# A re-planned order of work: which engine takes the SBUF-only steps of an attention and feed-forward block, and in what sequence

## The chip, the core and the metric

The kernel runs on one core of a Trainium2 chip. A core has five engines that run side by side, each through its own queue in order: TensorE (PE in the profile; its weight loads are PEld), VectorE (DVE), ScalarE (ACT), GpSimd (POOL) and SyncE (SP), which here only issues DMAs. They meet through semaphores. The metric is device time in microseconds; lower is better.

## What is computed

Eight batches of 1024 rows by 256 columns pass through a layer norm, and its result through an attention block and a feed-forward block, whose results are added to the input:

```python
xn = _layernorm(x)
x  = x + attn(xn) + ffn(xn)

# attn: 16 heads of depth 16, no softmax
q, k, v = heads(xn @ Wq + bq), heads(xn @ Wk + bk), heads(xn @ Wv + bv)
q = elu(q) + 1;  k = elu(k) + 1
k = k / sqrt(sum(k * k, -1) + 1e-6)
y = xn + (q @ k.T @ v) @ Wo + bo
attn = layernorm(y) * gamma + beta

# ffn: three blocks of two linear layers; weights are 4-bit codes times scales, plus a low-rank term
h = xn
for blk in range(3):
    y = gelu(layernorm(linear(h, 2 * blk)) * g + b)
    h = linear(y, 2 * blk + 1) + h
```

## The kernel before

One batch is one iteration. `head` does batch 0 together with the one-time work (dequantising and transposing the weights, folding biases), a hardware loop runs `body` for batches 1 to 6, and `tail` does batch 7. In each of the three, every engine has its own hand-laid list of steps, a planner's output that was written out; nothing reorders it at run time. An engine waits at a step until the semaphores of that step are there, and all that is queued behind waits too. The eight PSUM banks are dealt out by the tables HEAD_BANKS, BODY_BANKS and TAIL_BANKS: a use of a bank waits until the one listed before it has been read.

Products are made more exact by splitting each operand into a high part (rounded to fp32r) and a low part (the rest), so one product becomes three. The steps of a batch, with h for a half of its rows (512), j for the feed-forward block, m or p for a chunk of columns or a pair of row tiles:

- Feed-forward: `first_high` and `first_low` (TensorE, L1590 and L1603) make the first linear layer; `ffn_rows` (VectorE, L1006) takes it out of PSUM; `ffn_square` (ScalarE, L664) and `ffn_root` (GpSimd, L446 and L432) make its norm; `normalise` scales the rows (VectorE L1013, ScalarE L670 or GpSimd L453); `turn` (TensorE, L1612) transposes; `gelu` (ScalarE, L678); `g_higher` (VectorE L1032 or ScalarE L683) makes the high part and `g_lower` (L269, VectorE or GpSimd) the low part; `second_high` and `second_low` (TensorE, L1625 and L1633) make the second linear layer; `ffn_residual` (VectorE, L1027) adds the state; `h_higher` (ScalarE L687, VectorE L1036) and `h_lower` (L274, GpSimd or VectorE) split the new state for the next block. In the last block `rows_state`, `rows_high` and `rows_low` stand in place of the second layer, and `finish` (L1131) adds the result to RES.
- Keys: `project_k` (TensorE, L1680), `k_exp` and `k_square` (ScalarE), `k_elu` and `k_sum` (VectorE); then `k_rstd` (VectorE, L1053 to L1069), an inverse root by three Newton rounds in a chain of eleven small operations on 128x128 values, each waiting for the one before; `k_hat` (VectorE, L1075) scales the keys; `add_g` (TensorE, L1690) multiplies them by the rows.
- Queries and the rest of attention: `project_q` (TensorE, L1701), `q_exp`, `q_elu`, `q_higher`, `q_lower` (L279); `make_vk`, `make_m`, `attend` (TensorE); `att_y` (VectorE L1115), `base_xn` (L290), `scale_gamma` (L297), `ln2_root` (GpSimd), `att_result` (VectorE, L1124).
- The next batch: `ln1_statistics` (VectorE, L989) on X as soon as it is loaded, `ln1_root` (GpSimd), `ln1_normalise` (ScalarE, L657), `xt` (TensorE transposes), `xt_lower` (VectorE).

SyncE's list per batch is: load RES (two halves, each after the store of the batch before), load X of the next batch (two halves), store two halves after `finish`. So X of the next batch is asked for after the last store of the batch before.

Before the first weights arrive, `keep_busy` (TensorE, L1742) multiplies constants into a bank that nobody reads:

```python
def head():
    vec_transpose()
    keep_busy()          # six times
    lb_transpose()
    weight_transpose(0)
```

Of the kernel before, what the change touches and what calls it, by code (L numbers as in the profile page):

```python
# [2134 lines left out]
```

## Time and profile before

| | |
|---|---|
| time, median of 3 runs | 632.3 us (632.04 to 633.45) |
| time of the profiled execution | 634.26 us, of which the span of its instructions 632.5 us |
| PE busy | 591.9 us, 94% of the span |
| DVE busy | 546.9 us, 86% |
| ACT busy | 432.0 us, 68% |
| POOL busy | 398.9 us, 63% |
| DMA | 46 GB/s on average |

Busy is the union of an engine's instructions. PE's are pipelined, so that one matmul of 256 columns shows 283 ns and the next may start 120 ns later. Idle time in front of an instruction is put down to what released it. The granted clock of TensorE is given as a share of full speed: 1.00 is 2.4 GHz and 0.50 is 1.2 GHz.

### The profile page before, as it was taken

The numbers are of one execution on the slowest core, as the hardware profiler recorded it, in microseconds if no ns is written. First come the engines' busy times: TensorE is split into PE (matmuls) and PEld (weight loads), VectorE is DVE, ScalarE is ACT, GpSimd is POOL, SyncE is SP. The second block draws the span as 40 slices with busy tenths as digits, with TensorE's granted clock in tenths as the row PEclk, the third lists the DMA queues.
The fourth block names the chain that finished last, engine by engine and source line by source line (L and its number), as shares of the span: only waits on it lengthen the run. The fifth ranks groups of instructions, "written<-read, shape, count | busy, mean of one in ns | idle before, by whom it ended". The sixth has DMA issues, their size and how long they took to land.

```text
span 632.5 us, 12323 instructions
## 1 busy us (share of the span) xinstructions
PE 591.9 (94%) x4003; PEld 541.1 (86%) x4003; DVE 546.9 (86%) x999; ACT 432.0 (68%) x1035; POOL 398.9 (63%) x443
## 2 busy tenths in 40 slices
...
GB/s 256 39 17 118 0 2 26 175 2 2 1 119 80 0 0 0 192 6 0 0 0 199 0 0 0 46 153 0 0 0 120 79 0 0 0 134 2 0 1 67
DMA packets 11463, 29.05 MB, mean 46 GB/s; under 512 B 2592, under 2 KB 4272, under 8 KB 11440
## 3 DMA queue, kind: packets, MB, share of 16 engines
...
q14 instruction: 10, 0.08, 0.0%
...
## 4 chain that ended last, share of the span: by engine, by line
PE 40%; DVE 31%; issue 14%; POOL 8%; ACT 5%; DMA 1%; DVEq 1%; ACTq 0%; POOLq 0%
PE bank L1690 11%; PE bank L1590 5%; POOL hTl L274 4%; DVE hT L1027 4%; PE bank L1701 4%; DVE gl L269 3%; PE bank L1734 3%; DVE RES L1124 3%; DVE gh L1032 3%; PE bank L1680 3%; ACT fw L678 3%; DVE ss L1047 2%; PE bank L1612 2%; DVE RES L1131 2%; DVE guess_off L1062 2%
## 5 line engine op out<-in xcount | busy, mean ns | idle before, releaser
L274 POOL TENSOR_TENSOR hTl<-hT,hTh 128x512 fp32r<-128x512 f32 x56 | 76.2, 1376 | 53.1 <-ACT hTh L687 51.5
L664 ACT ACTIVATE gl<-yb 128x256 fp32r<-128x256 f32 x192 | 77.8, 407 | 41.6 <-DVE yb L1006 41.2
L1690 PE MATMUL bank<-K,XN 128*128 128x256 f32 x256 | 68.5, 429 | 19.3 <-DVE K L1075 19.3
L446 POOL TENSOR_TENSOR vef<-msf,eps_ffn 128x4 f32<-128x4 f32 x48 | 15.4, 320 | 112.8 <-ACT gl L664 112.8
L1690 PEld LDWEIGHTS bank<-K,XN 128*128 128x128 f32 x256 | 55.2, 219 | 30.5 <-DVE K L1075 21.2
L678 ACT ACTIVATE fw<-bank,vec 128x512 f32<-128x512 f32 x96 | 71.1, 775 | 10.7 <-PE bank L1612 10.5
L1006 DVE TENSOR_TENSOR yb<-bank,b1r 128x512 f32<-128x512 f32 x96 | 62.3, 680 | 13.6 <-PE bank L1603 13.3
L1032 DVE TENSOR_SCALAR gh<-fw 128x512 fp32r<-128x512 f32 x72 | 42.6, 597 | 31.8 <-ACT fw L678 31.8
L269 POOL TENSOR_TENSOR gl<-fw,gh 128x512 fp32r<-128x512 f32 x32 | 48.3, 1509 | 29.2 <-DVE gh L1032 21.6
L1590 PE MATMUL bank<-WTl,hTh 128*128 128x256 f32 x256 | 63.3, 283 | 0.0
L1590 PE MATMUL bank<-WTh,hTh 128*128 128x256 f32 x256 | 63.2, 282 | 0.0
L269 DVE TENSOR_TENSOR gl<-fw,gh 128x512 fp32r<-128x512 f32 x64 | 62.6, 987 | 0.4
L432 POOL TENSOR_TENSOR rsf<-vef,neghalf 128x4 f32<-128x4 f32 x48 | 52.2, 1087 | 3.8
L1612 PE MATMUL bank<-ident,yb 128*128 128x128 f32 x384 | 50.9, 272 | 0.1
L432 POOL TENSOR_TENSOR rs<-ve,neghalf 128x2 f32<-128x2 f32 (+1 forms) x48 | 40.6, 845 | 15.9 <-DVE ve L997 13.4
L1590 PEld LDWEIGHTS bank<-WTl,hTh 128*128 128x128 f32 x256 | 48.7, 190 | 1.3 <-issue 0.2
L1590 PEld LDWEIGHTS bank<-WTh,hTh 128*128 128x128 f32 x256 | 48.7, 190 | 1.1
L687 ACT ACTIVATE hTh<-hT 128x512 fp32r<-128x512 f32 x56 | 34.4, 631 | 20.3 <-DVE hT L1027 19.9
L696 ACT ACTIVATE E<-bank,neg 128x512 f32<-128x512 f32 x32 | 21.2, 685 | 37.5 <-PE bank L1680 37.4
L1612 PEld LDWEIGHTS bank<-ident,yb 128*128 128x128 f32 x384 | 43.9, 140 | 2.3 <-issue 0.3
L453 POOL TENSOR_TENSOR yb<-yb,rsf 128x512 f32<-128x512 f32 x40 | 42.7, 1067 | 3.1
L290 POOL TENSOR_TENSOR XNB<-XN,bo_r 128x512 f32<-128x512 f32 x32 | 44.5, 1399 | 0.0
...
## 6 DMA issues: line engine op xcount, KB each, us to landing
...
```

What stands on the lines that cost most here:

```text
L269: engine.tensor_tensor(gl[:, h, m, :], fw[:, h, m, :], gh[:, h, m, :].bitcast(F32), ALU.subtract).then_inc(g_low[h][m], 1)
L274: engine.tensor_tensor(hTl[m][:, half(h)], hT[m][:, half(h)], hTh[m][:, half(h)].bitcast(F32), ALU.subtract).then_inc(h_low[h][m], 1)
L290: engine.tensor_tensor(XNB[:, 2 * p:2 * p + 2, :], XN[:, 2 * p:2 * p + 2, :], bo_r[:].unsqueeze(1).broadcast_to([P, 2, D]), ALU.add).then_ ...
L432: return pool.tensor_tensor(dst, var, neghalf[:, 0:n], ALU.pow)
L453: pool.tensor_tensor(rows, rows, rsf[:, h, 2 * p:2 * p + 2].unsqueeze(2).broadcast_to([P, 2, D]), ALU.mult).then_inc(xhat_ready[h], 1)
L664: act.activation(gl[:, h, p, t % 2 * D:(t % 2 + 1) * D], yb[:, h, t, :], ACT.Square, scale=1.0 / DEPTH, accum_out=msf[:, h, t:t + 1]).then ...
L678: act.activation(fw[:, h, m, :], bank[n][:], ACT.Gelu, bias=lnb[:, m, j:j + 1], scale=lng[:, m, j:j + 1]).then_inc(g_ready[h], 1)
L1006: dve.tensor_tensor(yb[:, h, 2 * p:2 * p + 2, :], bank[n][:].rearrange("p (t d) -> p t d", t=2), b1r[:, j, :].unsqueeze(1).broadcast_to([P ...
L1032: dve.tensor_scalar(gh[:, h, m, :], fw[:, h, m, :], 1.0, 0.0, ALU.mult, ALU.add).then_inc(g_high[h][m], 1)
L1590: pe.matmul(bank[n][:, t * D:(t + 1) * D], high[:, tile], w[:, 2 * j, k, :], start=(k == 0 and t == 0 and w is WTl), stop=False, skip_grou ...
L1612: ins = pe.transpose(bank[n][:, t * P:(t + 1) * P], yb[:, h, t, m * P:(m + 1) * P], ident[:])
L1690: ins = pe.matmul(bank[n][:, c * D:(c + 1) * D], XN[:, t, c * P:(c + 1) * P], K[:, t, :], start=(t == 0 and c == 0), stop=(t == NT - 1), s ...
```

## The change

All four lists are laid out anew, in head, body and tail, and so are the bank tables. Each step still computes what it did. What differs, apart from the order, is which engine takes a step. In one batch:

| step | before | after |
|---|---|---|
| `h_lower`, 8 in a batch | GpSimd 7, VectorE 1 | GpSimd 2, VectorE 6 |
| `q_lower`, 4 | GpSimd 2, VectorE 2 | VectorE 4 |
| `base_xn`, 4 | GpSimd 4 | GpSimd 2, VectorE 2 |
| `scale_gamma`, 4 | GpSimd 3, VectorE 1 | GpSimd 1, VectorE 3 |
| `g_lower`, 12 | GpSimd 4, VectorE 8 | GpSimd 5, VectorE 7 |
| `normalise`, 12 | GpSimd 5, ScalarE 3, VectorE 4 | GpSimd 3, ScalarE 5, VectorE 4 |
| `g_higher`, 12 | VectorE 9, ScalarE 3 | VectorE 5, ScalarE 7 |
| `h_higher`, 8 | ScalarE 7, VectorE 1 | ScalarE 5, VectorE 3 |
| table loads of ScalarE | 4 | 6 (8 in the tail) |

In the head `keep_busy` runs twice instead of six times, and first of all. `k_rstd` and the first three `k_hat` now stand in VectorE's list ahead of `ffn_residual(1, 0)`, and the first `add_g` on TensorE behind `second_low(1, 0)`. `ln1_statistics(i + 1, 0)` moves from behind the last `k_hat` to a place ahead of `k_elu(2)`. SyncE's list stays. Body lists, with the second halves of three of them cut:

```diff
@@ bank tables (one line of each as an example; the three tables are rewritten)
 BODY_BANKS = [
-    [("f", 0, 0, 0), ("t", 0, 0, 1), ("s", 0, 0, 1), ("t", 1, 1, 0), ("s", 1, 1, 1), ("r", 0)],
...
+    [("f", 0, 0, 0), ("f", 1, 0, 0), ("s", 0, 0, 0), ("f", 0, 1, 0), ("t", 0, 1, 1), ("s", 0, 1, 1),
+     ("f", 0, 2, 0), ("f", 1, 2, 0), ("r", 0)],
...
-IDLE_BANK = 7
+IDLE_BANK = 0
@@ GpSimd, body
 def body(i):
+    ffn_root(i, 0, 0)
+    g_lower(pool, i, 0, 0, 1)
+    base_xn(pool, i, 3, BODY)
+    ffn_root(i, 1, 0)
+    normalise(i, 1, 0, 1)
+    h_lower(pool, i, 0, 0, 1)
+    ln1_root(i + 1, 0)
+    g_lower(pool, i, 1, 0, 0)
+    g_lower(pool, i, 1, 0, 1)
+    ffn_root(i, 0, 1)
     base_xn(pool, i, 0, BODY)
-    ffn_root(i, 0, 0)
-    normalise(i, 0, 0, 1)
-    ffn_root(i, 1, 0)
-    normalise(i, 1, 0, 0)
-    q_lower(pool, i, 0, 0)
-    g_lower(pool, i, 0, 0, 1)
-    q_lower(pool, i, 0, 1)
-    g_lower(pool, i, 1, 0, 1)
-    h_lower(pool, i, 0, 0, 0)
-    h_lower(pool, i, 0, 0, 1)
-    h_lower(pool, i, 1, 0, 1)
-    h_lower(pool, i, 1, 0, 0)
-    ffn_root(i, 0, 1)
-    normalise(i, 0, 1, 0)
-    base_xn(pool, i, 3, BODY)
-    base_xn(pool, i, 1, BODY)
     ffn_root(i, 1, 1)
-    normalise(i, 1, 1, 1)
-    g_lower(pool, i, 0, 1, 1)
-    ln1_root(i + 1, 0)
+    normalise(i, 1, 1, 0)
     ln1_root(i + 1, 1)
-    base_xn(pool, i, 2, BODY)
-    h_lower(pool, i, 0, 1, 0)
-    h_lower(pool, i, 0, 1, 1)
+    g_lower(pool, i, 1, 1, 0)
+    ffn_root(i, 0, 2)
     h_lower(pool, i, 1, 1, 1)
-    ffn_root(i, 0, 2)
     ln2_root(i, 0)
-    scale_gamma(pool, i, 0, BODY)
     ln2_root(i, 1)
+    g_lower(pool, i, 0, 2, 1)
     ffn_root(i, 1, 2)
     normalise(i, 1, 2, 1)
-    g_lower(pool, i, 0, 2, 0)
-    scale_gamma(pool, i, 2, BODY)
     ln2_root(i, 2)
     ln2_root(i, 3)
     scale_gamma(pool, i, 3, BODY)
@@ ScalarE, body, first half
     ffn_square(i, 0, 0, 0)
     ffn_square(i, 0, 0, 1)
     k_square(i, 0)
-    ffn_square(i, 1, 0, 1)
-    ffn_square(i, 1, 0, 0)
-    q_exp(i, 0, 0, BODY)
     k_exp(i, 1, BODY)
-    q_exp(i, 0, 1, BODY)
+    k_exp(i, 2, BODY)
     act.preload_act_table(ACT.Gelu)
     gelu(i, 0, 0, 0, BODY)
     gelu(i, 0, 0, 1, BODY)
+    ffn_square(i, 1, 0, 1)
     k_square(i, 1)
+    ffn_square(i, 1, 0, 0)
+    act.preload_act_table(ACT.Exp)
+    k_exp(i, 3, BODY)
+    k_square(i, 2)
+    h_higher(i, 0, 0, 0)
+    h_higher(i, 0, 0, 1)
+    q_exp(i, 0, 0, BODY)
+    k_square(i, 3)
+    normalise(i, 1, 0, 0)
+    q_exp(i, 0, 1, BODY)
+    act.preload_act_table(ACT.Gelu)
     gelu(i, 1, 0, 0, BODY)
+    g_higher(i, 1, 0, 0)
     gelu(i, 1, 0, 1, BODY)
-    act.preload_act_table(ACT.Exp)
-    k_exp(i, 2, BODY)
-    k_exp(i, 3, BODY)
-    h_higher(i, 0, 0, 0)
-    k_square(i, 2)
-    h_higher(i, 0, 0, 1)
-    k_square(i, 3)
-    h_higher(i, 1, 0, 0)
-    h_higher(i, 1, 0, 1)
+    g_higher(i, 1, 0, 1)
     ffn_square(i, 0, 1, 0)
     ffn_square(i, 0, 1, 1)
-    q_exp(i, 1, 0, BODY)
+    q_higher(i, 0, 0)
     normalise(i, 0, 1, 1)
-    q_exp(i, 1, 1, BODY)
-    act.preload_act_table(ACT.Gelu)
+    normalise(i, 0, 1, 0)
+    h_higher(i, 1, 0, 1)
     gelu(i, 0, 1, 0, BODY)
-    ffn_square(i, 1, 1, 1)
-    ffn_square(i, 1, 1, 0)
     g_higher(i, 0, 1, 0)
     gelu(i, 0, 1, 1, BODY)
-    normalise(i, 1, 1, 0)
-    q_higher(i, 1, 0)
-    g_higher(i, 0, 1, 1)
+    act.preload_act_table(ACT.Exp)
+    q_exp(i, 1, 0, BODY)
+    ffn_square(i, 1, 1, 0)
+    ffn_square(i, 1, 1, 1)
+    ln1_normalise(i + 1, 0, BODY)
+    h_higher(i, 0, 1, 0)
...
@@ VectorE, body, first half
 def body(i):
     ffn_rows(i, 0, 0, 0, BODY)
     ffn_rows(i, 0, 0, 1, BODY)
+    base_xn(dve, i, 1, BODY)
+    base_xn(dve, i, 2, BODY)
     k_elu(i, 0, BODY)
+    k_sum(i, 0)
+    normalise(i, 0, 0, 1)
+    normalise(i, 0, 0, 0)
+    k_elu(i, 1, BODY)
+    ffn_rows(i, 1, 0, 0, BODY)
     ffn_rows(i, 1, 0, 1, BODY)
-    ffn_rows(i, 1, 0, 0, BODY)
-    normalise(i, 0, 0, 0)
-    k_sum(i, 0)
-    q_elu(i, 0, 0, BODY)
-    q_higher(i, 0, 0)
-    q_elu(i, 0, 1, BODY)
-    k_elu(i, 1, BODY)
-    normalise(i, 1, 0, 1)
     g_higher(i, 0, 0, 0)
-    q_higher(i, 0, 1)
     g_higher(i, 0, 0, 1)
     g_lower(dve, i, 0, 0, 0)
+    ln1_statistics(i + 1, 0)
+    k_elu(i, 2, BODY)
     k_sum(i, 1)
-    g_higher(i, 1, 0, 0)
-    g_lower(dve, i, 1, 0, 0)
-    g_higher(i, 1, 0, 1)
     ffn_residual(i, 0, 0, 0, BODY)
-    k_elu(i, 2, BODY)
     ffn_residual(i, 0, 0, 1, BODY)
+    ln1_mean_var(i + 1, 0)
     k_elu(i, 3, BODY)
+    h_lower(dve, i, 0, 0, 0)
     k_sum(i, 2)
+    q_elu(i, 0, 0, BODY)
+    k_sum(i, 3)
+    ffn_rows(i, 0, 1, 1, BODY)
+    ffn_rows(i, 0, 1, 0, BODY)
+    k_rstd(i)
+    k_hat(i, 0)
+    k_hat(i, 1)
+    k_hat(i, 2)
     ffn_residual(i, 1, 0, 0, BODY)
     ffn_residual(i, 1, 0, 1, BODY)
-    k_sum(i, 3)
-    ffn_rows(i, 0, 1, 0, BODY)
-    ffn_rows(i, 0, 1, 1, BODY)
-    k_rstd(i)
-    k_hat(i, 0)
+    q_elu(i, 0, 1, BODY)
+    h_higher(i, 1, 0, 0)
+    q_higher(i, 0, 1)
+    h_lower(dve, i, 1, 0, 0)
+    h_lower(dve, i, 1, 0, 1)
+    ln1_statistics(i + 1, 1)
+    g_higher(i, 0, 1, 1)
+    q_lower(dve, i, 0, 0)
+    ffn_rows(i, 1, 1, 0, BODY)
+    g_lower(dve, i, 0, 1, 1)
     ffn_rows(i, 1, 1, 1, BODY)
-    k_hat(i, 1)
-    ffn_rows(i, 1, 1, 0, BODY)
-    k_hat(i, 2)
+    q_lower(dve, i, 0, 1)
+    g_lower(dve, i, 0, 1, 0)
     k_hat(i, 3)
-    ln1_statistics(i + 1, 0)
     q_elu(i, 1, 0, BODY)
-    ln1_mean_var(i + 1, 0)
-    q_elu(i, 1, 1, BODY)
-    ln1_statistics(i + 1, 1)
-    ln1_mean_var(i + 1, 1)
-    g_lower(dve, i, 0, 1, 0)
-    g_higher(i, 1, 1, 0)
-    g_higher(i, 1, 1, 1)
...
@@ TensorE, head
 def head():
-    vec_transpose()
     keep_busy()
     keep_busy()
-    keep_busy()
-    keep_busy()
-    keep_busy()
-    keep_busy()
+    vec_transpose()
     lb_transpose()
     weight_transpose(0)
     xt(0, 0, 0, None)
     xt(0, 0, 1, None)
     weight_transpose(1)
     qk_sums()
+    bias_rows(0)
+    first_high(0, 0, 0, 0, HEAD)
     v_sums()
-    first_high(0, 0, 0, 0, HEAD)
-    bias_rows(0)
     first_high(0, 0, 0, 1, HEAD)
     first_low(0, 0, 0, 1, HEAD)
+    first_low(0, 0, 0, 0, HEAD)
     xt(0, 1, 0, None)
     xt(0, 1, 1, None)
     weight_transpose(2)
-    first_low(0, 0, 0, 0, HEAD)
     weight_transpose(3)
     weight_transpose(4)
     first_high(0, 1, 0, 0, HEAD)
     first_high(0, 1, 0, 1, HEAD)
     first_low(0, 1, 0, 1, HEAD)
+    project_k(0, 0, HEAD)
...
@@ TensorE, body, first half
 def body(i):
     first_high(i, 0, 0, 0, BODY)
     first_high(i, 0, 0, 1, BODY)
-    first_low(i, 0, 0, 1, BODY)
     first_low(i, 0, 0, 0, BODY)
     project_k(i, 0, BODY)
+    first_low(i, 0, 0, 1, BODY)
+    project_k(i, 1, BODY)
+    project_k(i, 2, BODY)
     first_high(i, 1, 0, 0, BODY)
     first_high(i, 1, 0, 1, BODY)
+    first_low(i, 1, 0, 1, BODY)
     first_low(i, 1, 0, 0, BODY)
-    first_low(i, 1, 0, 1, BODY)
-    project_q(i, 0, 0, BODY)
-    project_k(i, 1, BODY)
-    project_q(i, 0, 1, BODY)
     turn(i, 0, 0, 0, BODY)
-    project_k(i, 2, BODY)
     turn(i, 0, 0, 1, BODY)
     project_k(i, 3, BODY)
-    turn(i, 1, 0, 0, BODY)
-    turn(i, 1, 0, 1, BODY)
     second_high(i, 0, 0, 0, BODY)
     second_high(i, 0, 0, 1, BODY)
     second_low(i, 0, 0, BODY)
+    project_q(i, 0, 0, BODY)
+    project_q(i, 0, 1, BODY)
+    first_high(i, 0, 1, 0, BODY)
+    first_high(i, 0, 1, 1, BODY)
+    first_low(i, 0, 1, 1, BODY)
+    first_low(i, 0, 1, 0, BODY)
+    turn(i, 1, 0, 0, BODY)
+    project_q(i, 1, 0, BODY)
+    turn(i, 1, 0, 1, BODY)
+    project_q(i, 1, 1, BODY)
     second_high(i, 1, 0, 0, BODY)
     second_high(i, 1, 0, 1, BODY)
     second_low(i, 1, 0, BODY)
-    first_high(i, 0, 1, 0, BODY)
-    first_high(i, 0, 1, 1, BODY)
-    first_low(i, 0, 1, 0, BODY)
-    first_low(i, 0, 1, 1, BODY)
+    add_g(i, 0, BODY)
+    add_g(i, 1, BODY)
+    turn(i, 0, 1, 0, BODY)
     first_high(i, 1, 1, 0, BODY)
-    project_q(i, 1, 0, BODY)
+    turn(i, 0, 1, 1, BODY)
     first_high(i, 1, 1, 1, BODY)
     first_low(i, 1, 1, 1, BODY)
-    project_q(i, 1, 1, BODY)
     first_low(i, 1, 1, 0, BODY)
-    turn(i, 0, 1, 1, BODY)
-    turn(i, 0, 1, 0, BODY)
-    add_g(i, 0, BODY)
-    add_g(i, 1, BODY)
+    second_high(i, 0, 1, 0, BODY)
     add_g(i, 2, BODY)
-    second_high(i, 0, 1, 0, BODY)
+    second_high(i, 0, 1, 1, BODY)
+    second_low(i, 0, 1, BODY)
...
```

## Rows read from the trace of the kernel before

**Rows 1.** Stretches: length; PE, PEld, DVE, ACT, POOL busy (instructions); PE clock, DMA

```profile
0.00:25.00 25.00, 16.25 (x89) 13.10 (x89) 9.89 (x38) 7.80 (x14) 9.81 (x33) 1.00 0.65 186
...
106.00:179.40 73.40, 69.62 (x486) 64.29 (x485) 66.07 (x122) 53.31 (x128) 47.76 (x51) 1.00 0.13 44
179.40:254.90 75.50, 71.37 (x487) 65.54 (x486) 67.00 (x119) 53.36 (x129) 48.78 (x52) 0.98 0.12 42
...
330.00:405.00 75.00, 71.26 (x485) 65.42 (x485) 66.44 (x120) 53.34 (x128) 47.87 (x52) 0.98 0.12 42
...
555.30:632.50 77.20, 69.48 (x469) 63.76 (x468) 64.58 (x104) 43.67 (x111) 44.66 (x45) 0.97 0.12 42
```

**Rows 2.** Who waited for whom on PE, 330 to 405 us: total, times, longest

```profile
PE bank L1690 <- DVE K L1075: 2.7, 1, 2.7
PE bank L1590 <- DVE RES L1131: 0.5, 1, 0.5
```

**Rows 3.** VectorE's timeline, Newton chain: start, us, instruction

```profile
356.42 0.42 DVE L1053 TENSOR_SCALAR sse<-ss 128x128 f32<-128x128 f32 x1
...
359.10 0.29 DVE L1060 TENSOR_TENSOR guess_sq<-guess 128x128 f32<-128x128 f32 x1
359.43 1.12 DVE L1062 SCALAR_TENSOR_TENSOR guess_off<-guess_sq,sse 128x128 f32<-128x128 f32 x1
...
361.87 1.23 DVE L1060 TENSOR_TENSOR guess_sq<-guess 128x128 f32<-128x128 f32 x1
...
363.79 0.69 DVE L1075 TENSOR_TENSOR K<-K,rk 128x512 f32<-128x512 f32 x1
364.40 0.68 DVE L1006 TENSOR_TENSOR yb<-bank,b1r 128x512 f32<-128x512 f32 x1
```

**Rows 4.** GpSimd's timeline over the same stretch

```profile
359.36 1.04 POOL L453 TENSOR_TENSOR yb<-yb,rsf 128x512 f32<-128x512 f32 x1
360.36 2.60 POOL L290 TENSOR_TENSOR XNB<-XN,bo_r 128x512 f32<-128x512 f32 x2
```

**Rows 5.** PE alone in two stretches: us, PE busy (matmuls), clock, DMA

```profile
364.50:367.90 3.40, 3.37 (x8) 0.50 0.00 0
...
140.90:144.30 3.40, 3.39 (x16) 1.00 0.01 2
```

**Rows 6.** Groups of VectorE's instructions, 330 to 405 us: busy, mean ns | idle

```profile
L269 DVE TENSOR_TENSOR gl<-fw,gh 128x512 fp32r<-128x512 f32 x8 | 8.0, 1008 | 0.0
...
L297 DVE TENSOR_TENSOR Y<-Y,gamma_r 128x512 f32<-128x512 f32 x1 | 0.7, 674 | 0.0
```

**Rows 7.** Groups of ScalarE's instructions over the whole span

```profile
L683 ACT ACTIVATE gh<-fw 128x512 fp32r<-128x512 f32 x24 | 14.8, 619 | 0.0
...
L847 ACT ACT_TABLE_LOAD x6 | 7.7, 1283 | 0.1
```

**Rows 8.** PE's timeline, one half's second layer, then the next step

```profile
349.49 0.63 PE L1625 MATMUL bank<-gh,WTl 128*128 128x512 f32 x2
...
352.31 0.28 PE L1590 MATMUL bank<-WTl,hTh 128*128 128x256 f32 x1
```

**Rows 9.** VectorE's timeline: the last step of a batch

```profile
334.02 0.67 DVE L1131 TENSOR_TENSOR RES<-bank,RES 128x512 f32<-128x512 f32 x1
```

**Rows 10.** SyncE's timeline: the loads of X for the next batch

```profile
338.32 0.92 SPq L303 DMA_DIRECT2D X<-in_L_attn_x_dram  x2
```

**Rows 11.** The same two loads, 330 to 405 us: us from issue to landing

```profile
DMA to landing us min/median/max: 5.9/6.2/6.6
```

**Rows 12.** PE's timeline in the head

```profile
8.86 7.56 PE L1742 MATMUL bank<-mean_w,ident 128*128 128x128 f32 x48
```

**Rows 13.** GpSimd's timeline in the head: the first weight's scaling

```profile
10.21 1.06 POOL L470 TENSOR_TENSOR XNB<-XNB,hT 128x512 f32<-128x512 f32 x1
```

**Rows 14.** PE alone in two stretches of the head

```profile
8.90:12.90 4.00, 4.00 (x20) 1.00 1.07 294
12.90:16.20 3.30, 3.30 (x31) 1.00 1.07 376
```

More of the change, by code:

```diff
@@ L807, in head @@
                 ffn_square(0, 1, 1, 0)
[L808 to L819 removed]
+                q_exp(0, 1, 1, HEAD)
@@ new lines, in head @@
+                h_higher(0, 0, 1, 0)
+                g_copy(0, HEAD)
+                xt_high(1, 0, 0, HEAD)
+                xt_full(1, 0, 0, HEAD)
+                act.preload_act_table(ACT.Gelu)
+                gelu(0, 1, 1, 0, HEAD)
+                g_higher(0, 1, 1, 0)
+                gelu(0, 1, 1, 1, HEAD)
+                m_copy(0, HEAD)
+                g_higher(0, 1, 1, 1)
+                ffn_square(0, 0, 2, 1)
+                q_higher(0, 1, 1)
+                ffn_square(0, 0, 2, 0)
@@ L956, in tail @@
-                gelu(i, 0, 1, 1, TAIL)
-                normalise(i, 1, 1, 0)
-                g_higher(i, 0, 1, 1)
+                ffn_square(i, 1, 1, 1)
                 g_copy(i, TAIL)
+                h_higher(i, 0, 1, 0)
+                act.preload_act_table(ACT.Exp)
+                q_exp(i, 1, 1, TAIL)
+                m_copy(i, TAIL)
+                act.preload_act_table(ACT.Gelu)
                 gelu(i, 1, 1, 0, TAIL)
                 gelu(i, 1, 1, 1, TAIL)
-                h_higher(i, 0, 1, 0)
@@ L1291, in head @@
-                k_sum(0, 2)
+                g_higher(0, 0, 0, 0)
+                weights_low(5)
+                g_lower(dve, 0, 0, 0, 0)
+                k_sum(0, 1)
+                ffn_rows(0, 1, 0, 0, HEAD)
+                g_higher(0, 0, 0, 1)
+                ln1_statistics(1, 0)
+                q_elu(0, 0, 0, HEAD)
+                k_elu(0, 2, HEAD)
+                ln1_mean_var(1, 0)
+                ffn_residual(0, 0, 0, 0, HEAD)
+                k_elu(0, 3, HEAD)
+                ffn_residual(0, 0, 0, 1, HEAD)
@@ L1297, in head @@
-                k_rstd(0)
-                k_hat(0, 0)
-                ffn_rows(0, 1, 1, 1, HEAD)
-                k_hat(0, 1)
-                ffn_rows(0, 1, 1, 0, HEAD)
-                k_hat(0, 2)
+                bias_row(2)
+                h_lower(dve, 0, 1, 0, 1)
+                h_higher(0, 1, 0, 0)
+                ln1_statistics(1, 1)
+                q_lower(dve, 0, 0, 0)
+                h_lower(dve, 0, 1, 0, 0)
+                k_hat(0, 2)
+                centre_out()
+                ffn_rows(0, 1, 1, 0, HEAD)
@@ L1303, in head @@
+                ffn_rows(0, 1, 1, 1, HEAD)
+                g_higher(0, 0, 1, 1)
+                g_lower(dve, 0, 0, 1, 0)
+                g_lower(dve, 0, 0, 1, 1)
+                q_higher(0, 0, 1)
+                k_hat(0, 3)
+                q_lower(dve, 0, 0, 1)
+                ffn_residual(0, 0, 1, 0, HEAD)
+                ffn_residual(0, 0, 1, 1, HEAD)
                 q_elu(0, 1, 0, HEAD)
                 q_elu(0, 1, 1, HEAD)
-                k_hat(0, 3)
-                ln1_statistics(1, 0)
```

733 lines of the change are left out of this document (356 added, 377 removed), and 58 rows, old and new, of tables (BODY_BANKS, HEAD_BANKS, TAIL_BANKS).

## The prediction, made before the changed kernel ran

> **What bounds the kernel now.** I read the stretches first, cut at the first matmul of each batch. Head and batch 0 take 106.0 us, batch 1 takes 73.4, the five batches from 179.4 to 555.3 take 375.9 together (75.2 each), the tail 77.2 [rows 1]. In the typical batch from 330 to 405 us PE is busy for 71.26 of 75.0 us, DVE for 66.44, ACT for 53.34, POOL for 47.87. TensorE sets the pace, and VectorE is close behind.
>
> The waits on PE come second. Of its 3.74 us without work 2.7 are one wait, that of `add_g` for the first `k_hat`, and 0.5 are `first_high(1, 0)` waiting for the last `finish` of the batch before [rows 2]; with the rest, 1.05 us are not `add_g`'s. VectorE's timeline says why `k_hat` is late. `k_rstd` lasts from 356.42 to 363.79. An uncaught step of it takes 0.29 us, the next starts 0.33 after it; three steps in a row, from 359.43 to 363.10, take 3.67 us in place of 0.99 [rows 3]. Over just that time GpSimd runs a row scaling and two `base_xn` [rows 4]: each caught step ends when the GpSimd operation under way has ended, and the next is caught by the next. The 2.68 us lost are PE's wait of 2.7.
>
> Third, the clock. After that wait PE makes 8 matmuls in 3.4 us at a clock of 0.50 (1.2 GHz); in batch 1 it makes 16 in 3.4 us at 1.00 [rows 5]. The half rate costs 1.7 us a batch, and accounts for 75.2 against 73.4 [rows 1]. Without waits and at full clock a batch lasts 75.0 - 3.74 - 1.7 = **69.6 us**. No order of the same matmuls goes below that.
>
> **GpSimd and VectorE.** GpSimd loses 13 operations per batch and gains one `g_lower`. At 1.30 us each, as two `base_xn` in a row take [rows 4], it falls by 12 x 1.30 = 15.6 to about 32 us, two thirds of now. VectorE gains 10 operations with two SBUF inputs on balance at 0.674 uncaught [rows 6], 6.7 us, and loses two copies, for which I take off 0.7 (bounds: nothing, and 1.3 at a two-input step's price). What it loses now by being caught is at least 5.4 us a batch: 8 x (1.008 - 0.674) = 2.7 in `g_lower` [rows 6], 2.7 in `k_rstd` [rows 3]. So it comes to 66.44 + 6.7 - 0.7 = 72.4 us caught as often as now, 67.0 never caught, and 70.6 if the catches fall as GpSimd's time does, which I take. VectorE gets nearly as tight as TensorE and covers nothing any more.
>
> The rows show a caught step that ends with GpSimd's operation [rows 3, 4]. The Trainium skill, page SBUF — State Buffer, section Who interferes with whom, states it as a lock held for the whole instruction while the second engine is fully blocked; the caught steps agree. Its page Perfetto Trace Analysis, section Optimizing Scalar/DVE Operations, says of these two engines that "offloading operations between those two might not help": by that the moved operations bring nothing, and VectorE stays at 72.4, the second rival below.
>
> **ScalarE** gains 4 copies of `g_higher`, loses 2 of `h_higher`, gains 4 row scalings and 2 table loads: at most 6 x 0.62 + 2 x 1.28 = 6.3 us [rows 7], so some 60 of 73. I cost it at nothing: PE and VectorE run beside it. Without that cover it costs at its places, two loads that each stand just ahead of a `gelu` or a `q_exp`.
>
> **The middle of the batch.** Up to `add_g(0)` VectorE now has, from the first `ffn_rows(0, 1)` on: two `ffn_rows` at 0.61 from start to start [rows 3], the chain uncaught, 7.37 - 2.68 = 4.69, and a `k_hat`, 0.69: 6.6 us. TensorE has over that time the last `first_low(0, 1)`, two `turn`, two `project_q` and the second layer of half 1. That layer's 12 matmuls of 512 columns take 2.82 us [rows 8], the 12 of two `project_q` as much; 8 transposes at 0.11, as products of 128 columns come [rows 14], 0.9; four matmuls of half the width 0.5: 7.0 us. So uncaught the wait is gone with 0.4 to spare, and each caught step adds 2.68 / 3 = 0.9. GpSimd has here, by its new list, a root of the next batch's norm, two `g_lower` and `ffn_root(0, 1)`; the two `g_lower` are free only when ScalarE has made the two copies ahead of them, which falls into the chain. I take two caught steps: 1.8 - 0.4 = **1.4 us** (bounds: 0 with none, 3.2 with four).
>
> Behind `k_hat(0)` VectorE has two more `k_hat`, two `ffn_residual`, a `q_elu` and the copy of `h_higher(1, 0, 0)`, six steps, 3.7 us, and `first_high(1, 1, 0)` waits for that copy. TensorE has two `add_g` in the meantime, 16 records, 3.4 us [rows 5], and a `turn`, 0.4: even, so I add nothing.
>
> **X.** `ln1_statistics(i + 1, 0)` now stands ahead of `k_elu(2)`, and behind it wait `k_sum(1)` and `ffn_residual(0, 0)`, and so `first_high(0, 1)` on PE. The last `finish` ends at 334.69 [rows 9], X is asked for at 338.32 [rows 10] behind a store and two loads of RES on SP's queue, and lands 5.9 to 6.6 us later [rows 11]: 9.5 to 10.2 after the `finish`. The new list has ten steps at 0.61 and six shorter ones between the two, 6.1 to 9.8 us. VectorE waits 0 to 4.1 us there where it now never does; its own waits for the norm's root fill part, and I take 0.7.
>
> The other 1.05 us of waits I leave as they are. Batch: 69.6 + 1.05 + 1.4 + 0.7 = **72.75 us**, without the half rate, as the wait is half of now.
>
> **The head.** `keep_busy` holds PE from 8.86 to 16.42 [rows 12], while the first scaled weight is ready at 11.27 [rows 13]; out of the way, up to 5.2 us come free. Two things take back: PE runs at 20 records per 4.0 us at first and at 31 per 3.3 us later [rows 14], the half rate, and with `keep_busy` done early the transposes may meet it: up to 4 us at half rate, 2.0. In batch 0 the wait for X counts too, 0.7. Sum -2.5 (bounds 0 and -5.2).
>
> **The sum.** Five batches 5 x 72.75 - 375.9 = -12.1; batch 1 -0.6; head -2.5; the tail loses the half rate and half of its wait, -3.0. That is -18.2: a span of 614.3 for 632.5, 616.1 for the profiled execution's 634.26, and **614.1 us** against the median of 632.3.
>
> **Rivals.** (1) The plan holds in full: at most one caught step, no wait for X. Batches of 70.2 to 71.2, five of them -25 to -20, batch 1 -3, head -3, tail -4.5: 597 to 602, say **600**. For it: the 0.4 to spare. Against: VectorE at 70.6. (2) The change doesn't do what it says: VectorE is caught as often, is busy 72.4 and waits for 2.6 (8.6 now): 75.0. Five batches -1, batch 1 +1.6, head -2.5: **630**. For it: more two-input steps, and either engine can be caught. Against: GpSimd runs a third less. (3) Slower: the chain, now ahead of `ffn_residual(1, 0)`, is caught in five steps; PE waits 4.1 us at `add_g(0)`, the clock falls as now, and half 1 is late with it. 69.6 + 1.05 + 4.1 + 0.7 + 1.7 = 77.15: five batches +9.9, batch 1 +3, head -2.5, tail +2, **644**. It decides from the fourth caught step: three with the half rate give 75.4, as now. For it: the chain's eleven small steps each start anew. Against: only three are caught now, with GpSimd busier.
>
> **Chances.** Forecast (605 to 625) 0.48, rival 1 0.20, rival 2 0.16 (half of it within 0.2%), rival 3 0.16. 0.2%, 1.3 us, is about what a measurement of this kernel can tell from no change. Faster 0.76, same 0.08, slower 0.16. The range runs from 600 to 634: it leaves out the lower half of rival 1 and most of rival 3.
>
> **What would show it.** Right: POOL near 32 us a batch, DVE at 69 to 71; PE's wait for `k_hat` at 1 to 2 us with two long steps in the chain; clock 1.00 in every batch; the first `first_high` near 22 us. Wrong: a wait of DVE at L989 for the load of X over 2 us, a wait of PE for `h_higher` or `gelu` in place of `k_hat`, or the half rate after a short wait.

## The result and the profile after

The changed kernel takes 615.12 us (median of 4 runs, 612.56 to 618.27) beside 632.88 for the kernel before: a ratio of 0.9722 (95% interval 0.9694 to 0.9751), faster. The forecast was 614.1. The profiled execution took 613.55 us, its span 611.5, where the forecast's sum had 616.1 and 614.3. Total and direction were right; by stages the forecast was less good.

| stretch | before [rows 1] | after | change | forecast |
|---|---|---|---|---|
| head and batch 0 | 106.0 us | 104.6 | -1.4 | -2.5 |
| batch 1 | 73.4 | 71.6 | -1.8 | -0.6 |
| five batches | 375.9 | 358.3 | -17.6 | -12.1 |
| tail | 77.2 | 77.0 | -0.2 | -3.0 |
| span | 632.5 | 611.5 | -21.0 | -18.2 |

The windows of the changed kernel, with the columns of [rows 1]; the last row is a typical batch:

```profile
0.00:21.30 21.30, 14.17 (x57) 11.14 (x58) 10.59 (x36) 6.77 (x12) 10.74 (x34) 0.84 0.76 218
21.30:104.60 83.30, 79.43 (x545) 72.01 (x544) 77.71 (x156) 64.67 (x151) 38.95 (x46) 1.00 0.08 27
104.60:176.20 71.60, 69.29 (x486) 64.23 (x485) 66.09 (x127) 58.50 (x138) 33.64 (x41) 1.00 0.14 45
176.20:534.50 358.30, 347.74 (x2423) 321.03 (x2422) 329.40 (x635) 290.27 (x681) 168.17 (x196) 1.00 0.13 44
534.50:611.50 77.00, 70.56 (x470) 63.97 (x468) 64.64 (x111) 52.85 (x123) 30.82 (x34) 0.97 0.12 42
...
319.55:391.20 71.65, 69.32 (x486) 64.25 (x485) 66.28 (x127) 58.09 (x137) 33.71 (x40) 1.00 0.12 44
```

GpSimd fell from 47.87 us a batch to 33.71 (forecast 32), ScalarE rose to 58.1 (at most 60). VectorE, which took ten two-input steps more, is as busy as before, 66.28 for 66.44 (forecast 70.6). The clock is 1.00 in all six batches of the loop. Who waited for whom, in the view of [rows 2]: first PE over the five batches from 176.2 us, then VectorE over the same, then PE in batch 0:

```profile
PE bank L1697 <- DVE K L1058: 8.0, 5, 2.3
PE bank L1597 <- ACT hTh L650: 1.5, 2, 0.8
PE bank L1597 <- DVE hTh L1019: 0.9, 2, 0.5
...
DVE st L972 <- DMA X<-in_L_attn_x_dram: 2.5, 2, 1.3
...
PE bank L1779 <- DVE yb L989: 2.0, 1, 2.0
PE bank L1708 <- DVE K L1025: 1.7, 1, 1.7
```

PE's wait for `k_hat` is still there, 2.3 us in three of the five batches; the wait for the last `finish` [rows 2] and the smaller ones are gone. Two batches wait otherwise: VectorE stands 1.25 us for X, PE then 0.75 for `h_higher`, 0.57 for `k_hat` and 0.47 for the next `h_higher`, and the batch is as long.

VectorE's timeline in the typical batch answers to [rows 3]:

```profile
336.90 0.67 DVE L980 TENSOR_SCALAR ve<-mv 128x4 f32<-128x4 f32 x1
...
338.08 1.45 DVE L273 TENSOR_TENSOR hTl<-hT,hTh 128x512 fp32r<-128x512 f32 x1
...
341.24 1.27 DVE L989 TENSOR_TENSOR yb<-bank,b1r 128x512 f32<-128x512 f32 x2
342.43 0.21 DVE L1036 TENSOR_SCALAR sse<-ss 128x128 f32<-128x128 f32 x1
342.68 0.23 DVE L1039 TENSOR_SCALAR guess<-sse 128x128 int32<-128x128 int32 x1
...
343.27 1.27 DVE L1045 SCALAR_TENSOR_TENSOR guess_off<-guess_sq,sse 128x128 f32<-128x128 f32 x1
...
344.90 1.27 DVE L1043 TENSOR_TENSOR guess_sq<-guess 128x128 f32<-128x128 f32 x1
...
346.85 0.29 DVE L1043 TENSOR_TENSOR guess_sq<-guess 128x128 f32<-128x128 f32 x1
347.18 0.29 DVE L1045 SCALAR_TENSOR_TENSOR guess_off<-guess_sq,sse 128x128 f32<-128x128 f32 x1
...
347.83 2.84 DVE L1058 TENSOR_TENSOR K<-K,rk 128x512 f32<-128x512 f32 x3
```

and GpSimd's, over the same stretch, to [rows 4]:

```profile
336.50 1.04 POOL L452 TENSOR_TENSOR yb<-yb,rsf 128x512 f32<-128x512 f32 x1
337.68 1.30 POOL L273 TENSOR_TENSOR hTl<-hT,hTh 128x512 fp32r<-128x512 f32 x1
...
343.03 1.36 POOL L268 TENSOR_TENSOR gl<-fw,gh 128x512 fp32r<-128x512 f32 x1 [2.07 <-ACT gh L646]
344.62 1.40 POOL L268 TENSOR_TENSOR gl<-fw,gh 128x512 fp32r<-128x512 f32 x1 [0.23 <-ACT gh L646]
...
346.63 1.05 POOL L431 TENSOR_TENSOR rsf<-vef,neghalf 128x4 f32<-128x4 f32 x1
347.66 1.26 POOL L289 TENSOR_TENSOR XNB<-XN,bo_r 128x512 f32<-128x512 f32 x1
```

Two steps of the chain are caught, by the two `g_lower` that the forecast named: 1.27 us each, ending 0.15 after GpSimd's operation. But `sse` now takes 0.21 and the first guess 0.23, where `sse` took 0.42 in [rows 3] and the guess behind it ran from 356.87 to 358.09, 1.21 us: these two had been caught as well. And the first `k_hat` is caught by `base_xn`: three take 2.84 us.

PE's timeline in the head answers to [rows 12]:

```profile
3.62 3.41 PE L1749 MATMUL bank<-mean_w,ident 128*128 128x128 f32 x16 [3.62 <-POOL head_mask L425]
...
11.28 1.09 PE L1819 MATMUL bank<-ident,XNB 128*128 128x128 f32 x4 [2.42 <-POOL XNB L469]
...
21.31 0.28 PE L1597 MATMUL bank<-WTl,xTh 128*128 128x256 f32 x1
```

The first scaled weight is no longer kept waiting by `keep_busy`: PE waits for it, 2.42 us, and the first `first_high` starts at 21.31 us, where it stood at 25.02.

### The profile page after: what moved, and what is told of

The parts are those of the page before. It is cut to its first block, busy times and chain, and to the rows that moved or that the text cites. A ratio compares the mean times of both kernels' runs of the same rounds, so it can differ in the third digit from the quotient of the medians.

```text
span 611.5 us, 12347 instructions
## 1 busy us (share of the span) xinstructions
PE 581.2 (95%) x3971; PEld 532.4 (87%) x3971; DVE 548.4 (90%) x1063; ACT 473.1 (77%) x1101; POOL 282.3 (46%) x347
## 4 chain that ended last, share of the span: by engine, by line
PE 58%; DVE 24%; issue 7%; DMA 5%; POOL 3%; ACT 1%; DVEq 1%; SPq 0%; POOLq 0%
PE bank L1597 10%; PE bank L1697 8%; PE bank L1741 5%; PE bank L1610 5%; PE bank L1632 5%; DMA X<-in_L_attn_x_dram 4%; PE bank L1619 4%; PE bank L1687 4%; PE bank L1662 3%; PE bank L1640 3%; DVE guess_off L1045 2%; DVE hT L1010 2%; DVE guess_sq L1043 2%; PE bank L1577 2%; DVE K L1058 2%
## 5 line engine op out<-in xcount | busy, mean ns | idle before, releaser
L268 POOL TENSOR_TENSOR gl<-fw,gh 128x512 fp32r<-128x512 f32 x40 | 55.9, 1399 | 76.0 <-DVE gh L1015 50.9
L641 ACT ACTIVATE fw<-bank,vec 128x512 f32<-128x512 f32 x96 | 72.3, 775 | 23.6 <-PE bank L1619 22.8
L1697 PE MATMUL bank<-K,XN 128*128 128x256 f32 x256 | 61.2, 388 | 12.6 <-DVE K L1058 12.6
L1597 PE MATMUL bank<-WTl,hTh 128*128 128x256 f32 x256 | 66.5, 295 | 2.5 <-ACT hTh L650 1.5
L1697 PEld LDWEIGHTS bank<-K,XN 128*128 128x128 f32 x256 | 48.5, 193 | 22.6 <-DVE K L1058 15.7
L431 POOL TENSOR_TENSOR rs<-ve,neghalf 128x2 f32<-128x2 f32 (+1 forms) x48 | 48.4, 1007 | 29.5 <-DVE ve L980 27.0
L1597 PEld LDWEIGHTS bank<-WTh,hTh 128*128 128x128 f32 x256 | 48.8, 191 | 0.2
L633 ACT ACTIVATE yb<-yb,rsf 128x256 f32<-128x256 f32 x80 | 35.3, 497 | 13.9 <-POOL rsf L431 13.9
L1632 PE MATMUL bank<-gh,WTl 128*128 128x512 f32 x128 | 43.0, 417 | 0.0
L268 DVE TENSOR_TENSOR gl<-fw,gh 128x512 fp32r<-128x512 f32 x56 | 38.9, 700 | 3.9 <-ACT gh L646 3.7
L650 ACT ACTIVATE hTh<-hT 128x512 fp32r<-128x512 f32 x40 | 24.4, 626 | 22.5 <-DVE hT L1010 22.4
L659 ACT ACTIVATE E<-bank,neg 128x512 f32<-128x512 f32 x32 | 21.8, 684 | 24.5 <-PE bank L1687 19.0
L1632 PE MATMUL bank<-gh,WTh 128*128 128x512 f32 x128 | 40.3, 396 | 0.0
L1610 PE MATMUL bank<-WTh,hTl 128*128 128x256 f32 x256 | 39.9, 291 | 0.2
```

Source lines behind the costliest of these rows:

```text
L268: engine.tensor_tensor(gl[:, h, m, :], fw[:, h, m, :], gh[:, h, m, :].bitcast(F32), ALU.subtract).then_inc(g_low[h][m], 1)
L431: return pool.tensor_tensor(dst, var, neghalf[:, 0:n], ALU.pow)
L633: ins = act.activation(yb[:, h, t, :], yb[:, h, t, :], ACT.Copy, scale=rsf[:, h, t:t + 1])
L641: act.activation(fw[:, h, m, :], bank[n][:], ACT.Gelu, bias=lnb[:, m, j:j + 1], scale=lng[:, m, j:j + 1]).then_inc(g_ready[h], 1)
L1597: pe.matmul(bank[n][:, t * D:(t + 1) * D], high[:, tile], w[:, 2 * j, k, :], start=(k == 0 and t == 0 and w is WTl), stop=False, skip_grou ...
L1610: ins = pe.matmul(bank[n][:, t * D:(t + 1) * D], low[:, tile], WTh[:, 2 * j, k, :], start=False, stop=(k == NC - 1), skip_group_check=True)
```

## The experiments

Two questions had to be told apart. Does GpSimd's operation beside the chain make `k_hat` late (the lock), or is the chain late by its length and start? And does the gain come from GpSimd's work going to other engines, or only from where its operations stand?

**b_move_base: the kernel before, two GpSimd steps moved.**

```diff
 def body(i):                          # GpSimd
     normalise(i, 0, 1, 0)
-    base_xn(pool, i, 3, BODY)
-    base_xn(pool, i, 1, BODY)
     ffn_root(i, 1, 1)
...
     base_xn(pool, i, 2, BODY)
+    base_xn(pool, i, 1, BODY)
+    base_xn(pool, i, 3, BODY)
```

> The kernel before, with one thing of the new plan alone: in the loop over batches two base_xn leave the place in GpSimd's order beside the Newton chain (behind normalise(0, 1, 0)) for one behind base_xn(2), where GpSimd has 3.5 us idle. Theory (the lock): the two caught steps that ended with these two operations fall away, about 1.9 us; one step under normalise stays caught. PE's wait for k_hat goes from 2.7 to 0.5 to 1.0 us, the half rate behind it goes too (1.7 us), so a batch comes to 71.3 to 72.0 us and the whole kernel to 610 to 617 us: nearly the gain of the whole change from two moved lines. Rival (the chain is late by its own length and its late start; the catches only coincide): the wait stays near 2.7, the batch at 75, the time at 630 to 634. Second rival (the catch moves on to other steps that matter as much): chain short, but PE waits as long elsewhere, time 625 to 632.

Measured: 624.25 us, ratio 0.9851 (0.9808 to 0.9893). PE's waits from 326.5 to 399.7 us:

```profile
PE bank L1570 <- ACT XN L657: 1.8, 1, 1.8
PE bank L1590 <- DVE RES L1131: 0.8, 1, 0.8
PE bank L1690 <- DVE K L1075: 0.8, 1, 0.8
```

The wait for `k_hat` falls from 2.7 to 0.77 and the half rate goes from the loop, as the lock has it; a chain that was late by itself would have left both. But the time lies above the 610 to 617 us that were expected, near the second rival's 625 to 632: a batch lasts 73.2 us, as PE now waits 1.76 for the next batch's XN.

**a_move_base: the changed kernel, one GpSimd step moved, in the loop and in the tail.**

```diff
 def body(i), tail(i):                 # GpSimd
     ffn_root(i, 0, 1)
-    base_xn(pool, i, 0, ...)          # in the tail: three steps earlier, ahead of two g_lower
     ffn_root(i, 1, 1)
     normalise(i, 1, 1, 0)
+    base_xn(pool, i, 0, ...)
```

> The changed kernel, with base_xn(0) in the loop and in the tail moved from its place between ffn_root(0, 1) and ffn_root(1, 1) to one behind normalise(1, 1, 0), where GpSimd is idle. It now catches the first k_hat in the loop (1639 ns in place of 679) and one Newton step in the tail. Theory: the wait of PE for the first k_hat goes from 2.27 to 1.3 us in the loop, a batch from 71.66 to 70.7, and in the tail from 2.38 to 1.4, without the half rate there; six batches 5.8 and the tail 1 to 2.5 less, in all 605 to 608 us against 613.5 of the profiled execution. Rival (VectorE is the bound by then, its work only shifts): the wait at add_g shrinks, but another of about 1 us appears behind it for h_higher or the residual; batch 71.4 to 71.7, time 611 to 615.

Measured: 633.66 us, ratio 1.0002 (0.9976 to 1.0028): the whole gain is lost by one step moved. The wait for `k_hat` does shrink as forecast, to 0.58 to 1.34 in the loop; in the tail it is 1.40, the clock stays at 1.00, and the tail takes 74.6 us for 77.0. The loss has another place. PE's waits from 330.6 to 406 us, and then ScalarE's timeline:

```profile
PE bank L1577 <- ACT XN L620: 3.0, 1, 3.0
PE bank L1697 <- DVE K L1058: 1.3, 1, 1.3
```

```profile
374.14 2.07 ACT L620 ACTIVATE XN<-X,sh,rs 128x256 f32<-128x256 f32 x4 [4.23 <-POOL XNB L289]
```

ScalarE may overwrite XN only when `base_xn` has read it. Its new place is 42 us into the batch in place of 28; ScalarE stood idle for 4.23 us, PE for 2.99, and the half rate followed in every batch (75.2 to 76.4 us). Neither theory had this reader, and the time lies outside both of their ranges. It explains b_move_base too, where ScalarE waits for the same reader:

```profile
ACT XN L657 <- POOL XNB L290: 4.0, 1, 4.0
```

Both moves were made again with XN in mind.

**b_move_base2.** `base_xn(1)` goes behind `normalise(i, 1, 1, 1)`, `base_xn(3)` stays behind `base_xn(2)`.

> b_move_base took the wait for k_hat from 2.7 to 0.77 and the half rate away, but PE then waited 1.76 us for the next batch's XN, which ScalarE may only overwrite once base_xn has read it, and 0.35 more at the batch's start. So the two base_xn go to places of their own: base_xn(1) directly behind normalise(1, 1, 1), base_xn(3) behind base_xn(2). If the reader of XN was the cause, the wait of 1.76 goes, and a batch falls from 73.19 to 71.4 to 72.0 us: 613 to 618 us in all. If it was not (X or ScalarE itself is late), the wait stays and the time is 623 to 626.

Measured: 613.68 us, ratio 0.9681 (0.9665 to 0.9698). The five batches from 178.2 us, and VectorE's timeline:

```profile
178.20:536.60 358.40, 348.28 (x2422) 321.49 (x2422) 326.52 (x596) 266.46 (x640) 244.18 (x255) 1.00 0.13 44
```

```profile
348.54 0.41 DVE L1053 TENSOR_SCALAR sse<-ss 128x128 f32<-128x128 f32 x1
348.99 1.22 DVE L1056 TENSOR_SCALAR guess<-sse 128x128 int32<-128x128 int32 x1
...
351.55 1.12 DVE L1062 SCALAR_TENSOR_TENSOR guess_off<-guess_sq,sse 128x128 f32<-128x128 f32 x1
```

XN's wait is gone. The five batches take 358.4 us, as in the changed kernel (358.3), with GpSimd still at 48.8 a batch. So in the loop the move of work between engines is not needed for the gain: two steps out of the chain's way bring as much. What the moves between engines bring by themselves, in the old order, no run shows. The one step that is still caught late in the chain is the one under `normalise`; `sse` and the guess stay caught, under `h_lower`.

**a_move_base2.** `base_xn(i, 0)` goes behind `ln1_root(i + 1, 0)` in the loop, ahead of the chain; in the tail it stands as in a_move_base.

> a_move_base shortened the wait for k_hat as the lock would have it (2.27 to 1.33 in the loop, 2.38 to 1.40 and no half rate in the tail), but base_xn(0) behind normalise(1, 1, 0) held the next batch's XN, and PE waited 2.99 us for it, with the half rate behind. Now base_xn(0) goes ahead of the chain instead, behind ln1_root(1, 0), where GpSimd is idle for 2 us, and in the tail, which has no next batch, it stays behind normalise(1, 1, 0). If the lock and the reader of XN are the two causes: no wait for XN, the wait for k_hat 0.6 to 1.4, a batch of 70.7 to 71.6, the tail 74.6 for 77.0: 604 to 611 us. If VectorE is the bound by then, the batch stays at 71.65, and only the tail gains: 611 to 613.

Measured: 607.99 us, ratio 0.9596 (0.9578 to 0.9614). Windows of the five batches and of the tail:

```profile
175.30:531.50 356.20, 347.38 (x2422) 321.08 (x2421) 326.67 (x635) 290.18 (x681) 168.15 (x196) 1.00 0.13 44
531.50:606.10 74.60, 69.17 (x470) 62.74 (x468) 64.95 (x111) 52.78 (x123) 30.57 (x34) 1.00 0.13 43
```

Four of the six loop batches last 70.7 us and wait 1.3 for `k_hat`, 0.96 less, one caught step. The other two wait for X and last 71.8 and 72.3.

**a_dose2: more GpSimd work beside the chain.**

```diff
     g_lower(pool, i, 1, 0, 1)
+    base_again(pool, i, 0)            # XNB <- XN + bo_r once more
+    base_again(pool, i, 1)
     ffn_root(i, 0, 1)
     base_xn(pool, i, 0, BODY)
```

> The changed kernel with two more base_xn of the same rows on GpSimd behind the two g_lower of half 1 in the loop (the same result is written again): a dose of GpSimd work beside the second half of the Newton chain. Theory: each operation catches one more step, so four steps of the chain are caught; PE's wait goes from 2.27 to 3.3 to 4.3 us, the clock falls to 0.50 behind it again as in the kernel before (1.7 us), and a batch lasts 74.3 to 75.5 us: 630 to 638 us in all, the price of my third rival. If only the wait grows and the clock stays: 72.7 to 73.6, 620 to 626. Rival (GpSimd's work beside the chain costs nothing by itself): batch 71.7, 613 to 616.

Measured: 627.51 us, ratio 0.9919 (0.9891 to 0.9948). VectorE's and GpSimd's timelines:

```profile
347.74 1.27 DVE L1058 SCALAR_TENSOR_TENSOR guess_off<-guess_sq,sse 128x128 f32<-128x128 f32 x1
...
349.37 1.27 DVE L1056 TENSOR_TENSOR guess_sq<-guess 128x128 f32<-128x128 f32 x1
350.67 1.27 DVE L1058 SCALAR_TENSOR_TENSOR guess_off<-guess_sq,sse 128x128 f32<-128x128 f32 x1
351.98 1.30 DVE L1062 SCALAR_TENSOR_TENSOR guess<-guess_off,guess 128x128 f32<-128x128 f32 x1
```

```profile
350.45 2.68 POOL L299 TENSOR_TENSOR XNB<-XN,bo_r 128x512 f32<-128x512 f32 x2
```

Each operation catches one step, four in all. PE waits 3.3 us (2.56 in the batches that wait for X). The half rate is back in five of the six batches of the loop; the six last 73.4 to 75.4 us. The mechanism is that of the third rival; the total lies 2.5 us under the expected range, as three batches wait less and one keeps its clock.

**a_newton_pool2: the Newton rounds on GpSimd.** As a_move_base2, with the loop of `k_rstd` on GpSimd, four operations a round, and, in head and loop, both `g_lower(1, 0, *)` on VectorE.

> a_move_base2, and the Newton steps on GpSimd itself in all stages, behind base_xn(0) in the loop (GpSimd waits there today); sse, the first guess and the halved sse stay on VectorE, ahead of the two ffn_rows; g_lower(1, 0, 0) and (1, 0, 1) go from GpSimd to VectorE in the head and the loop. Each of the three rounds is four two-input operations. Theory (the chain is late by the lock): the engine that catches the chain runs it. Twelve steps at 0.28 from start to start, as mr and sh of the norm's root take, are 3.4 us, up to 5.5 if VectorE's steps catch some of them (vef goes from 198 to 335 and 640 so today); k_hat is ready at about PE's arrival, the wait at add_g is 0 to 0.7, and a batch lasts 69.4 to 70.4 us: 597 to 606 us in all. VectorE falls from 66 to about 62 us a batch. Rival (each step costs as much on GpSimd as rsf or rs do, 0.7 to 1.3): the chain takes 9 us or more, PE waits 4 or more, batch 74 and up, 630 or more.

Measured: 626.96 us, ratio 0.9908 (0.9882 to 0.9934). GpSimd's timeline:

```profile
344.53 0.40 POOL L470 TENSOR_TENSOR guess_sq<-guess 128x128 f32<-128x128 f32 x1 [0.56 <-DVE half_sse L1060]
345.01 0.46 POOL L472 TENSOR_TENSOR guess_off<-guess_sq,half_sse 128x128 f32<-128x128 f32 x1
345.55 0.96 POOL L474 TENSOR_TENSOR guess_off<-guess_off,half 128x128 f32<-128x128 f32 x1
346.58 0.79 POOL L478 TENSOR_TENSOR guess<-guess_off,guess 128x128 f32<-128x128 f32 x1
```

A miss, by a size. The 0.28 us a step came from operations on 128x4; on 128x128 a step takes 0.40 to 0.47, about 0.5 from start to start, and two are drawn out by VectorE's steps. The chain lasts 6.9 us where 3.4 to 5.5 were expected, and PE waits 2.7 to 3.2 in the loop where 0 to 0.7 were.

**The head.** a_keep_busy_as_before is the changed kernel with

```diff
-    keep_busy()                       # twice
     vec_transpose()
+    keep_busy()                       # six times
```

and b_keep_busy_early the kernel before with the reverse.

> The changed kernel with keep_busy as in the kernel before: six times behind vec_transpose, in place of twice ahead of it. Theory (keep_busy holds PE while the first scaled weights wait, my head term): the first transposes of the weights start at about 16 us in place of 11, and the first first_high moves from 21.3 to 24.5 to 26.0; batch 0 stays at 82 to 83.5; in all 3 to 4.5 us more than the changed kernel, 616 to 619. Rival (the earlier first_high comes from v_sums, which the new order puts behind it, 2 us of PE, and the start is bound by the loads): the first first_high stays within 1 us of 21.3.

> The kernel before with keep_busy alone as in the changed kernel, twice and ahead of vec_transpose. Theory: the first first_high moves from 25.0 to 21 to 23 us (up to 5.2 earlier, less up to 2 for transposes at half rate), the rest of the head and batch 0 as before (81.0): 629 to 632 us. Rival (v_sums, which stays ahead of the first first_high here, carried the gain): first_high at 24 to 25, 633.

Measured: b_keep_busy_early takes 631.20 us, ratio 0.9955 (0.9940 to 0.9970); its first `first_high` stands at 21.72 us for 25.02 in the kernel before. a_keep_busy_as_before moves it from 21.31 to 23.69 us, between its theory (24.5 to 26.0) and its rival (within 1 us of 21.3); its times (612.91 to 621.73, median 619.58, ratio 0.9766, 0.9749 to 0.9784) spread too far to size this by the total. Its PE, in the head:

```profile
8.58 7.19 PE L1749 MATMUL bank<-mean_w,ident 128*128 128x128 f32 x48
```

So `keep_busy` on the path costs 2.4 to 3.3 us in these pairs. They are single executions: the traces of other runs with the same heads have the first `first_high` at 25.0 to 26.0 us (the old head), 20.8 to 21.7 (the old head with `keep_busy` early) and 20.1 to 21.3 (the new head), so that such a difference is good to about 1 us. Of the 1.3 us that are left with `keep_busy` as before (25.02 to 23.69), the order explains 0.6: v_sums, 1.69 us of PE, goes behind the first `first_high`, and `bias_rows(0)`, 1.10 us, ahead of it. The other 0.7 is within that spread.

**Both kernels mended.** b_three_moves is b_move_base2 with `keep_busy` early and, in the tail, `base_xn(0)` and `base_xn(1)` behind `normalise(i, 1, 1, 1)`. a_best is a_move_base2 with `base_xn(0, 3)` of the head behind `normalise(0, 1, 1, 0)` and the statistics of batch 1's first half behind `k_elu(0, 3)`.

> The kernel before with three moves and nothing else of the plan: base_xn(1) and base_xn(3) in the loop as in b_move_base2, base_xn(0) and base_xn(1) in the tail behind normalise(1, 1, 1), keep_busy early as in b_keep_busy_early. If the stages add up: loop as in b_move_base2 (71.7 us a batch), the tail from 77.2 to 73.5 to 74.5 (its wait for k_hat from 2.77 to about 0.8, no half rate), the head 0 to 4 us less: 606 to 611 us, as fast as or faster than the changed kernel. If the tail's wait comes back at another place: 611 to 614.

> a_move_base2, with batch 0 mended in the same way: base_xn(3) in the head goes behind normalise(1, 1, 0), off the chain's last step (one caught step, 0.96 us of the wait of 2.0 at bias_rows(2)), and the statistics of the next batch go behind k_elu(3), so that no k_elu waits behind the load of X (0.7 to 1.7 us of PE's wait at project_q). If both hold, batch 0 falls from 83.8 to 81.5 to 82.5 us, and the time to 605 to 607. If the X wait only moves to the Newton chain, which now stands behind the statistics, batch 0 stays at 83 or more and the time at 608.

Measured: b_three_moves 608.48 us, ratio 0.9595 (0.9582 to 0.9609); a_best 605.62, ratio 0.9547 (0.9534 to 0.9560), the fastest here. The tail of b_three_moves, then three windows of a_best:

```profile
532.80:606.50 73.70, 67.88 (x470) 62.58 (x468) 62.97 (x104) 43.66 (x111) 44.94 (x45) 0.99 0.13 44
```

```profile
20.00:102.10 82.10, 79.16 (x545) 72.10 (x544) 77.64 (x156) 64.85 (x151) 40.27 (x47) 1.00 0.08 27
...
174.30:529.10 354.80, 347.09 (x2423) 321.03 (x2422) 327.01 (x635) 290.14 (x681) 168.03 (x196) 1.00 0.13 44
529.10:603.70 74.60, 69.12 (x470) 62.70 (x468) 64.96 (x111) 52.75 (x123) 30.59 (x34) 1.00 0.13 43
```

Three moves in the old plan beat the whole new one by 6.6 us. In a_best's batch 0 the wait behind the chain fell from 2.0 to 1.4 us, and VectorE no longer waits for X; but the statistics now stand ahead of a `ffn_residual`, and PE waits 1.5 us for that at a `first_high`, where it had waited 1.7 for `k_elu`.

## Why the prediction was right, and where it was not

**Right.** The bound, the place and the cause: PE sets the pace, the chain under GpSimd's operations makes it wait, the half rate follows. b_move_base and a_dose2 show it from both sides, less and more. The two caught steps and the two `g_lower` that catch them came as forecast, the clock of the loop too, and `keep_busy` as the head's cost.

**Closer in the total than in its parts.** Against the forecast the five batches gave 5.5 us more and batch 1 1.2 more, head and batch 0 1.1 less and the tail 2.8 less, and these errors partly cancel. A batch of 71.65 us is nearer to the first rival's 70.2 to 71.2 than to the 72.75 forecast, though that rival's conditions, at most one caught step and no wait for X, did not hold. That the time came within 1.0 us of 614.1 is in part luck; the four runs alone lie 5.7 us apart. Of the signs named, VectorE's 69 to 71 us (66.28) and the wait of 1 to 2 us (2.27) did not come, and two signs of being wrong came in part: VectorE's wait of over 2 us for X, in batch 0, and PE's wait for `h_higher`, in two of the five batches.

**Mis-sized: the wait at `add_g(0)`,** forecast 1.4 us, measured 2.27 in the typical batch. Three terms were off. The uncaught chain, 4.69 us in the forecast, is 3.44: the 5.40 measured (342.43 to 347.83) less 2 x 0.98. I had subtracted only the catches that differed from a neighbour of the same form; `sse` and the guess, caught in every batch, passed for long operations. Against that, `k_hat` was taken uncaught; `base_xn` catches it, +0.96, as a_move_base2 shows. And VectorE came to its `ffn_rows` late: `ve` (0.67 for 0.17) and `h_lower` (1.45 for 0.68) were caught ahead of it, 1.27 us, and it starts at 341.24, 1.08 after PE began the last `first_low` at 340.16. VectorE's 8.23 us up to the end of the first `k_hat` and the 1.08 against PE's 7.09 give 2.22. So "two caught steps" was right for the chain, but the chain was not all of the path.

**Wrong: "the other 1.05 us of waits I leave as they are".** They are gone: the waits of PE in the typical batch are 2.3 us, all at `add_g`. With X's 0.7, which the typical batch does not have, they outweigh the 0.87 missing at `add_g`: 72.75 + 0.87 - 1.05 - 0.7 = 71.87, where 71.65 was measured. No run tells why each of these small waits went.

**VectorE** at 66.28 for 70.6. I let the catches fall as GpSimd's time does. Measured against the mean of the shortest tenth of each form they fell from 10.8 us in 13 steps to 6.06 in 8, and the 1.2 us of `sse` and guess come on top: 66.44 + 6.0 - 4.75 - 1.2 = 66.5. Where a step stands counts more than how busy GpSimd is.

**X.** The wait was forecast at 0.7 us; it is 0 in three of the five batches and 1.25 in two, and where it comes the catches fall otherwise and the batch lasts the same. In batch 0 it is 2.2 on VectorE, 1.7 on PE.

**Head, batch 0 and tail.** The head met the forecast's 22 us, at 21.3, and nearly by its terms. The first weight's transposes start 5.3 us earlier (11.28 for 16.59; up to 5.2 forecast). From there to `bias_rows(0)` at 20.21 PE takes 8.93 us, where it took 6.74 from 16.59 to v_sums at 23.33: 2.2 more for the same matmuls, with a granted clock of 0.50 from 11.3 to 16.7 us (2.0 forecast). The order's 0.6 was not in the sum. The forecast read [rows 14] as the half rate; they show only the pace, 0.20 and 0.11 us a record, with a granted clock of 1.00 in both. Batch 0 gave back 2.3 where 0.7 was forecast: besides X, four steps of its chain are caught, and 2.0 us of wait behind it were in no term. The tail's -3.0 did not come (-0.2): "loses the half rate and half of its wait" was carried over from the loop without a look at the tail's own list, where `h_lower`, `base_xn` and two `g_lower` catch four steps. Its wait is 2.38 us, with the half rate behind it. With `base_xn` out of the way (a_move_base) it is 1.40, the half rate is gone, and the tail takes 74.6 us for 77.2 before.

**The rivals.** The second (moving work does not help) had VectorE at 72.4 and did not come; but b_three_moves shows that moving work was not needed. The Trainium skill's sentence on this (Perfetto Trace Analysis, Optimizing Scalar/DVE Operations) is half borne out: VectorE took ten steps more and was no busier, yet the same gain is to be had with GpSimd's load left as it was. The third rival's mechanism is real, a_dose2, but not this plan's.
